# A spectral convolution on one core: TensorE works a whole tile between changes of tiling

## What was changed

TensorE takes two double units, a whole tile, between changes of tiling: it transposes both double units of the next tile, with the w matmuls (four each for two channel groups) and the h matmuls in between, and then runs the small matmuls of both double units of this tile. There are four copies of transposed x where there were two; the fourth lies in a part of `spec`. ScalarE and VectorE take their work a tile at a time, in an order that follows TensorE's. The DMA program is as it was.

```diff
+AHEAD = GROUPS + 2
...
-        xt = sb("xt", [P, 2, 2 * UNIT], F32)
-        yrest = xt[:].rearrange("p a b -> p (a b)")[:, 0:2 * YW]
+        xt_own = sb("xt", [P, 3, 2 * UNIT], F32)
+        xt = [xt_own[:, i, :] for i in range(3)] + [spec[:, 0:4 * UNIT].bitcast(F32)]
+        yrest = xt[0][:, 0:2 * YW]
...
-            def quarter(Q, groups=8, last=False):
-
-                for s in range(8):
-                    for half in range(2):
-                        if s < 7:
-                            turn_x(Q, s + 1, half)
-                        elif not last:
-                            turn_x(Q + 1, 0, half)
-                        inverse_h(Q, s, half)
-                    if last and s == 7:
-                        pe.wait_ge(xt_in, 2 * (8 * Q + s) + 2)
-                    if s < groups:
-                        whole_inverse_w(8 * Q + s + GROUPS + 2, s)
-                    linear(s)
+            def quarter(Q, with_groups=4, last=False):
+
+                for t in range(4):
+                    next_tile = None if last and t == 3 else (Q, 2 * t + 2) if t < 3 else (Q + 1, 0)
+                    for i in range(2):
+                        if next_tile:
+                            turn_x(next_tile[0], next_tile[1] + i, 0)
+                            turn_x(next_tile[0], next_tile[1] + i, 1)
+                        if i == 1 and t < with_groups:
+                            for m in range(2):
+                                whole_inverse_w(8 * Q + 2 * t + m + AHEAD, m)
+                        for r in range(2):
+                            inverse_h(Q, 2 * t + i, r)
+                    if not next_tile:
+                        pe.wait_ge(xt_in, 4 * (4 * Q + t) + 4)
+                    for i in range(2):
+                        linear(2 * t + i)
...
             def take_x(b, d, half):
                 g = b * STEPS + d
                 act.wait_ge(xt_done, 2 * g + half + 1)
-                wait(act, unit_done, g - 1)
-                act.copy(xt[:, d % 2, half * UNIT:(half + 1) * UNIT], bank[half][:]).then_inc(xt_in, 1)
+                wait(act, unit_done, g - 3)
+                act.copy(xt[d % 4][:, half * UNIT:(half + 1) * UNIT], bank[half][:]).then_inc(xt_in, 1)
...
             def inverse(b, last):
-                for d in range(STEPS):
-                    turned = None if last and d + 1 == STEPS else (b, d + 1) if d + 1 < STEPS else (b + 1, 0)
-                    m = d + GROUPS + 1
-                    if turned:
-                        take_x(*turned, 0)
-                    group(first_part, b, m)
-                    if turned:
-                        take_x(*turned, 1)
-                    group(second_part, b, m)
+                for t in range(TILES):
+                    next_tile = None if last and t + 1 == TILES else (b, 2 * t + 2) if t + 1 < TILES else (b + 1, 0)
+                    if next_tile:
+                        for i in range(4):
+                            take_x(next_tile[0], next_tile[1] + i // 2, i % 2)
+                    for part_of in (first_part, second_part):
+                        for m in range(2):
+                            group(part_of, b, 2 * t + m + AHEAD)
...
             def inverse(b, par):
-                for d in range(STEPS):
-                    m = d + GROUPS
-                    group(lambda _, n, v: row_part(1 - par, n, v), b, m)
-                    group(rest, b, m + 1)
-                    for r in range(2):
-                        add_x(b, 2 * d + r)
+                for t in range(TILES):
+                    pair = [2 * t + m + AHEAD for m in range(2)]
+                    for m in pair:
+                        group(rest, b, m)
+                    for u in range(4):
+                        add_x(b, 4 * t + u)
+                    for m in pair:
+                        group(lambda _, n, v: row_part((par + m // GROUPS) % 2, n, v), b, m)
```

More of the change, by code:

```diff
@@ L560, in linear @@
                             o = sub(bank[2 + (2 * s + r) % 4][e * C:(e + 1) * C, :], q, [[UW, C]])
-                            last = pe.matmul(o, xt[rows, s % 2, P * q + e * C:P * q + (e + 1) * C], w_two[rows, :],
+                            last = pe.matmul(o, xt[s % 4][rows, P * q + e * C:P * q + (e + 1) * C], w_two[rows, :],
                                              start=False, stop=q == UW - 1, skip_group_check=True,
@@ L564, in linear @@
                 last.then_inc(unit_done, 1)
-            def quarter(Q, groups=8, last=False):
-                for s in range(8):
-                    for half in range(2):
-                        if s < 7:
-                            turn_x(Q, s + 1, half)
-                        elif not last:
-                            turn_x(Q + 1, 0, half)
-                        inverse_h(Q, s, half)
-                    if last and s == 7:
-                        pe.wait_ge(xt_in, 2 * (8 * Q + s) + 2)
-                    if s < groups:
-                        whole_inverse_w(8 * Q + s + GROUPS + 2, s)
-                    linear(s)
-            for n in range(GROUPS + 2):
+            def quarter(Q, with_groups=4, last=False):
[14 more added lines that the diff above has]
+                        linear(2 * t + i)
+            for n in range(AHEAD):
                 whole_inverse_w(n, n)
-            for half in range(2):
-                turn_x(0, 0, half)
+            for i in range(2):
+                for half in range(2):
+                    turn_x(0, i, half)
             END = 4 * NB
@@ L588, in _ @@
                 quarter(Q)
-            quarter(END - 5, groups=6)
+            quarter(END - 5, with_groups=3)
             with pe.Fori(END - 4, END - 1) as Q:
-                quarter(Q, groups=0)
-            quarter(END - 1, groups=0, last=True)
+                quarter(Q, with_groups=0)
+            quarter(END - 1, with_groups=0, last=True)
         @block.scalar
@@ L731, in inverse @@
             def inverse(b, last):
-                for d in range(STEPS):
-                    turned = None if last and d + 1 == STEPS else (b, d + 1) if d + 1 < STEPS else (b + 1, 0)
-                    m = d + GROUPS + 1
-                    if turned:
-                        take_x(*turned, 0)
-                    group(first_part, b, m)
-                    if turned:
-                        take_x(*turned, 1)
-                    group(second_part, b, m)
-            first_part(0, 0, 0)
[L743 to L748, removed]
+                for t in range(TILES):
[6 more added lines that the diff above has]
+                            group(part_of, b, 2 * t + m + AHEAD)
+            first_part(0, 0, 0)
+            for m in range(AHEAD):
+                if m + 1 < AHEAD:
+                    group(first_part, 0, m + 1)
+                group(second_part, 0, m)
+            for i in range(4):
+                take_x(0, i // 2, i % 2)
             inverse(0, False)
@@ L910, in inverse @@
             def inverse(b, par):
-                for d in range(STEPS):
-                    m = d + GROUPS
-                    group(lambda _, n, v: row_part(1 - par, n, v), b, m)
-                    group(rest, b, m + 1)
-                    for r in range(2):
-                        add_x(b, 2 * d + r)
+                for t in range(TILES):
[6 more added lines that the diff above has]
+                        group(lambda _, n, v: row_part((par + m // GROUPS) % 2, n, v), b, m)
             rest(0, 0, 0)
-            for n in range(GROUPS):
-                group(rest, 0, n + 1)
-                row_part(0, n, n)
+            for m in range(AHEAD):
+                if m + 1 < AHEAD:
+                    group(rest, 0, m + 1)
+                group(lambda _, n, v: row_part(m // GROUPS, n, v), 0, m)
             inverse(0, 0)
```

## What the kernel has to compute

```python
kernel = kernel_real + 1j * kernel_imag
fft = jnp.fft.rfftn(points, axes=(1, 2))
idx1 = jnp.concatenate([jnp.arange(H - M1 // 2, H), jnp.arange(0, M1 // 2)])
modes = fft[:, idx1, :M2, :]
modes = jnp.einsum('xyij,bxyj->bxyi', kernel, modes)
spec = jnp.zeros((B, H, Wr, C), dtype=fft.dtype)
spec = spec.at[:, idx1, :M2, :].set(modes)
ifft = jnp.fft.irfftn(spec, s=(H, W), axes=(1, 2))
return ifft + points @ w_lin.T + points
```

## Baseline

| | before |
|---|---|
| time, median of 3 runs | 2479.73 us (2479.62 to 2483.98) |
| time of the profiled execution | 2488.79 us |
| its span | 2487.0 us |
| PE busy | 2121.1 us (85%) |
| PE weight loads busy | 1552.8 us (62%) |
| VectorE busy | 1505.9 us (61%) |
| ScalarE busy | 1434.0 us (58%) |
| GpSimd busy | 575.6 us (23%) |
| DMA, mean | 330 GB/s |

### Profiler output for the unedited kernel

One profiled execution on the slowest core, in us unless ns is written; L12 is line 12 of the kernel. 1 busy time (PEld: TensorE's weight loads), 2 busy tenths in 40 slices (PEclk: granted clock), 3 DMA queues, 4 the chain that ended last, 5 costly groups with the idle time before them and its releaser, 6 DMA issues.

```text
span 2487.0 us, 112483 instructions
## 1 busy us (share of the span) xinstructions
PE 2121.1 (85%) x47589; PEld 1552.8 (62%) x47589; DVE 1505.9 (61%) x2311; ACT 1434.0 (58%) x2501; POOL 575.6 (23%) x525
## 2 busy tenths in 40 slices
PE   5666767677665589999999999999999999999988
PEld 1332323233454277777778777777787787787766
DVE  0000000000277878888888888888888888888844
ACT  2232323233487667766767666676676676777733
POOL 0000000000100533333333333333333333333300
PEclk8998889888888599999999999999999999999989
DMA  9999999999642169999999999999999999999978
GB/s 394 420 420 421 420 420 420 421 420 421 213 97 54 68 233 338 343 329 341 335 331 340 336 331 342 329 346 327 334 341 334 330 345 329 343 340 340 345 276 330
DMA packets 163746, 820.53 MB, mean 330 GB/s; under 512 B 64787, under 2 KB 65293, under 8 KB 65293
## 3 DMA queue, kind: packets, MB, share of 16 engines
q1 hardware_dynamic: 163164, 818.76, 88.0%
q0 software_dynamic: 432, 0.21, 0.1%
HBM read 550.69 MB, written 268.44 MB: 329 GB/s over the span
## 4 chain that ended last, share of the span: by engine, by line
PE 55%; DMA 28%; issue 6%; DVE 6%; ACT 4%; SPq 1%; ACTq 0%; DVEq 0%; POOL 0%; POOLq 0%
DMA ring<-in_x 28%; PE bank L561 16%; PE bank L523 15%; PE bank L551 7%; PE bank L532 6%; PE bank L386 6%; DVE ring L907 2%; PE bank L419 2%; PE bank L402 2%; DVE brest L892 1%; DVE ring L897 1%; ACT ring L229 1%; SPq L249 1%; SPq L304 1%; ACT spec L216 1%
## 5 line engine op out<-in xcount | busy, mean ns | idle before, releaser
L342 POOL COPY copies<-spec 124x504 bf16 (+1 forms) x512 | 563.8, 1101 | 1139.9 <-PE bank L532 987.5
L907 DVE TENSOR_TENSOR ring<-bank,ring 128x512 f32<-128x512 f32 x1024 | 659.7, 686 | 269.3 <-PE bank L561 268.1
L719 ACT COPY xt<-bank 128x512 f32<-128x512 f32 x1024 | 607.8, 594 | 291.3 <-PE bank L523 255.0
L523 PE MATMUL bank<-ident,ring 128*128 128x128 f32 x4096 | 646.3, 280 | 48.9 <-DMA ring<-in_x 33.9
L561 PE MATMUL bank<-w_two,xt 64*64 64x64 f32 x32768 | 597.9, 221 | 5.8 <-issue 5.6
L561 PEld LDWEIGHTS bank<-w_two,xt 64*64 64x64 f32 x32768 | 526.7, 135 | 117.5 <-issue 117.5
L523 PEld LDWEIGHTS bank<-ident,ring 128*128 128x128 f32 x4096 | 473.5, 141 | 142.8 <-issue 55.9
L386 PE MATMUL bank<-ring,dft_h 128*32 128x512 f32 x2048 | 300.2, 721 | 195.7 <-DMA ring<-in_x 162.0
L729 ACT CAST b<-brest 126x512 bf16<-126x512 f32 x512 | 317.0, 619 | 240.0 <-DVE brest L892 240.0
L198 DVE COPY spec<-bank 128x336 f32<-128x336 f32 x64 | 47.7, 745 | 607.6 <-PE bank L402 602.6
L892 DVE SCALAR_TENSOR_TENSOR brest<-b,part,bank 126x512 f32<-126x512 bf16 x512 | 380.3, 743 | 39.5 <-ACT b L724 35.8
(11 more groups left out here) (46 smaller groups left out, 642.7 us busy)
## 6 DMA issues: line engine op xcount, KB each, us to landing
ring<-in_x SPq DMA_DIRECT2D x512, 1024.0 KB, 9.1
out_y<-ring SPq DMA_DIRECT2D x256, 1024.0 KB, 4.8
ring<-in_k_re SPq DMA_DIRECT2D x20, 320.0 KB, 3.8
ring<-in_k_im SPq DMA_DIRECT2D x20, 320.0 KB, 4.7
dft_w<-in_t_w SPq DMA_DIRECT2D x1, 160.0 KB
inv_w<-in_t_iw POOLq DMA_DIRECT2D x1, 124.0 KB, 8.2
ident<-in_t_id SPq DMA_DIRECT2D x1, 64.0 KB
inv_h<-in_t_ih POOLq DMA_DIRECT2D x1, 63.0 KB, 10.6
```

The costliest lines, as they stand in the source:

```text
L342: pool.tensor_copy(dst, src).then_inc(copies_in, 1)
L523: last = pe.transpose(bank[half][:, P * q:P * (q + 1)], ring[:, at:at + P], ident[:])
L719: act.copy(xt[:, d % 2, half * UNIT:(half + 1) * UNIT], bank[half][:]).then_inc(xt_in, 1)
L907: dve.tensor_tensor(x_unit, sub(bank[2 + u % 4][:], 0, [[1, UW], [UW, C]]), x_unit, ALU.add).then_inc(added, 1)
```

## A guess before measuring

TensorE was to wait for loads of x: 6.8 + 5.85 + 1.9 to 2.4 us per two tiles, 7.1 to 7.5 a tile, adding 220 to 320 us over 256 tiles. Forecast 2755 us, range 2670 to 2840.

## Timing with the edit

Change in run time: +19.8%.

The changed kernel takes 2971.69 us (2963.89 to 2983.64, 4 executions) against 2479.68 us: a ratio of 1.198, 95% interval 1.194 to 1.203. It is slower by 492 us, 1.92 us for each of the 256 tiles. The direction was predicted; the time lies outside the range, above its end of 2840 us.

The account below looks back on a forecast made before the run.

Parts of the forecast that it names:

- a load of x would no longer be there in time: Inverse stage, TensorE's first transpose: 4.3 us or less left for a load that lands in 6.8, where 7.5 were left before.
- The mis-sized term: Inverse stage, every two tiles: 5.85 us of TensorE's undisturbed work plus 1.9 to 2.4 us from matmuls to next issue.
- the sum: Inverse stage, every two tiles: load 6.8, work 5.85, way to next issue 1.9 to 2.4, together 14.6 to 15.1 us.
- A quicker load on less busy queues: Inverse stage, loads of x: somewhat quicker landing makes it 7.1 us a tile instead of 7.3 to 7.5.
- The gain of the batching: TensorE, inverse stage: one entry and one exit of the 64x64 tiling fewer per tile, 0.1 to 0.2 us less.
- The way to the other side: Inverse stage: loads land within 4 us, TensorE's 5.85 us set the pace, about 2380 us; chance of faster 0.05.

## Looking back

### Why the prediction was right in its direction and wrong in its size

The main cause of the slowdown is the lead, not the batching. The changed kernel transposes x a whole tile ahead of the small matmuls, with the same four slots of x and the same DMA program. With that lead alone put into the kernel before, which takes 2479.68 us, it took 2947.72 us; the whole change took 2971.69 us, and with the batching kept and the lead taken out 2454.89 us. Inside the lead's cost, some 157 us or more come from TensorE's clock: with needless transposes in the place of its longest waits the changed kernel took 2814.67 us, and the granted clock of the stage was 1.00 for 0.91.

- The prediction said that a load of x would no longer be there in time, and that was right. A load of x goes out behind the adds of one tile and is now needed about one tile later, where it had had one and a half. It still lands in 6.8 us (median). TensorE waited 8 times for 3.9 us in all in 306 us of the kernel before, and 26 times for 81.6 us in 400 us of the changed one. The load then stands on the chain of waits once for two tiles.
- The prediction added up, for two tiles, a load of 6.8 us and 7.75 to 8.25 us for a tile of TensorE's work and the way behind it to the next issue, 14.6 to 15.1 us. Measured were 16.45 us in the mean of eleven such turns: a load of 7.0 us, and 9.5 us from its landing to the next issue. The mis-sized term, and the step that failed, is this second one. The prediction saw that TensorE would wait and took its work at the durations of an engine that never waits. After a wait of 3.78 us the granted clock was 0.67 over the next 5.22 us, eight transposes took 1.44 us for 1.09 and two h matmuls 0.85 for 0.43, and the way from landing to issue took 9.73 us; in the two of the eleven turns in which the clock held at 1.00 it took 8.1 and 8.4 us. The difference, 1.2 us in two tiles, is some 155 us over 256 tiles (an estimate from these means) of the 217 us by which the forecast of 2755 us fell short.
- The Trainium skill's page "TensorE: Matmul & The Clock Gate", section "HAM oscillation — how this bites in real kernels", tells of a kernel whose work for a tile is shorter than its wait for data: the clock is lowered in the wait, and the next tile begins slow. The trace agrees that a tile begins slow after such a wait, in nine of the eleven turns, with a granted clock of 0.67 after the wait of 3.78 us and 1.00 where the waits were filled; but the work between two waits, two tiles, is longer here than the wait.
- That 8.1 to 8.4 us at the full clock lie so near the sum is partly luck. The sum went through a whole tile of TensorE's work; the way measured leaves out the small matmuls, but for one of the eleven turns, and goes from the transposes and w matmuls through a cast on ScalarE and VectorE's "rest" operation to the adds.
- A quicker load on less busy queues was held possible (7.1 us a tile). It didn't come: the median stayed at 6.8 us although the DMA engines were busy for only 70% of the time. That is a mean of full and empty stretches: during the wait of 3.78 us their share was 1.00, and once the transfers had landed it was 0.00.
- With the clock held by needless work, a tile took 7.48 us, at the upper end of the prediction's 7.3 to 7.5 us, and 2814.67 us lie inside its range of 2670 to 2840. So the sum was about right for a clock at 2.4 GHz, and the range, made around 7.32 us a tile, leaned to the quick side of it.
- The gain of the batching was put at 0.1 to 0.2 us a tile, with no row behind it, and that was too low: without a wait a tile's work measured 5.74 us, where two double units took 6.0. With the lead taken out and all waits counted a tile took 6.18 us, though (98.9 us for 16), against 6.25 before: a gap of 4.4 to 4.7 us on ScalarE once in 16 tiles, for which TensorE then waits, took back much of the gain, and 22 us (0.8%) were left.
- The way to the other side, that loads land within 4 us, didn't occur: of the eleven loads on the chain from 1506 to 1693 us none took less than 6.4 us.

How much of the 24 us between the lead alone and the whole change belongs to the batching isn't settled; the lead alone was measured once. The batching with the old lead of half a tile wasn't run. Whether a fifth slot of x, which would give a load one tile more time, turns the change into a gain wasn't tried.

### What to carry to other kernels

When work is regrouped into larger pieces, count for every loaded buffer the time from the event that frees its slot to its first use, and compare it with the landing time in the trace: a deeper lead between the engines eats the slots of the stage before it, even though nothing in the DMA program changes. Where the sum says that TensorE will wait, price the work after the wait at its slow durations too. And when two causes come in one change, run each alone: here the lead cost 468 us alone, and the batching without it gained 22 us.

### What the runs showed of the hardware beyond what was expected

- The order of two transfers in one queue: a 1 MB store with a load 0.6 us behind it lands in 4.8 us and the load in 6.8 us (medians). With the load first and the store 0.5 us behind it, they took 6.4 and 8.4 us (medians over 198 of each): the load hardly gained from standing first, and the store lost 3.6 us.
- Added work made a kernel faster: 24 transposes of the identity for every second tile, about 2.8 us of TensorE's time, took 157 us off; the granted clock of the inverse stage went from 0.91 to 1.00.
- ScalarE paused for 4.4 to 4.7 us once per image in the kernel with no lead, and for 3.1 us in the kernel before (at 1581.58 us), without a wait that the profile names.
